# Reordering DVE's and PE's steps in the merged attention of a convolution and expert kernel

### What does this kernel compute?

```python
def _attn(feat):                                  # feat: image, channel, pixel
    a = feat / (jnp.linalg.norm(feat, axis=1, keepdims=True) + EPS_ATTN)
    a = jax.nn.relu(jnp.einsum('bcn,bdn->bcd', a, a))        # Gram matrix, ReLU
    return a / (jnp.sum(a, axis=1, keepdims=True) + EPS_ATTN)
a1 = _attn(xf);  x_5 = einsum('bcd,bdn->bcn', a1, xf)        # first map
a2 = _attn(x_0); x_6 = einsum('bcd,bdn->bcn', a2, xf)        # second map
y = _cbr(x_0 + x_5 + x_6, w6)                     # 1x1 convolution, scale, ReLU
x = x + y
t = t + experts(_ln_t(t))                         # layer norm, logits, best of 8 experts
```

### Which lines change?

In DVE's step, `scale_features(c)` moves from behind `add_residual(c - 1)` to the head of the step, ahead of `add_products(c - 1)`. In PE's step, both pairs of Grams of chunk c+1 move ahead of the convolution of chunk c-1 and of both transposes. No instruction is added or removed, and buffers and semaphores stay as they are.

```diff
@@ TensorE, step(c)
                 if chosen is not None:
                     rank_tiles(1, chosen, len(batch_tiles(chosen)))
+                if c + 1 < CHUNKS:
+                    gram_pair(c + 1, 0)
+                    gram_pair(c + 1, 1)
                 if 1 <= c <= CHUNKS:
                     conv_tiles(c - 1)
-                if c + 1 < CHUNKS:
-                    gram_pair(c + 1, 0)
                 if ready is not None:
                     turn_tokens(ready, 0)
-                if c + 1 < CHUNKS:
-                    gram_pair(c + 1, 1)
-                if ready is not None:
                     turn_tokens(ready, 1)
@@ VectorE, step(c)
                 new, turned_k, chosen = (batch_at(c, lag) for lag in (2, 4, 5))
+                if c < CHUNKS:
+                    scale_features(c, c % 2)
                 if 1 <= c <= CHUNKS:
                     add_products(c - 1)
                 if chosen is not None:
                     place_best(choice, 1, chosen, batch_tiles(chosen))
                 if 1 <= c <= CHUNKS:
                     add_residual(c - 1)
-                if c < CHUNKS:
-                    scale_features(c, c % 2)
-                elif turned_k is not None:
+                if c >= CHUNKS and turned_k is not None:
                     choose(turned_k)
                 if new is not None:
                     scale_tokens(new)
```

### What did one profiled run look like?

The page is one execution under the profiler, slowest core; times in us unless marked ns, Lnnn a source line. Parts: engine busy times, 40 slices in busy tenths (PEclk is TensorE's granted clock), DMA queues, the critical chain, the costliest instruction groups (busy, mean ns, idle before and its releaser), DMA issues.

```text
span 845.6 us, 18635 instructions
## 1 busy us (share of the span) xinstructions
PE 626.9 (74%) x4431; PEld 532.1 (63%) x4432; DVE 464.7 (55%) x1677; ACT 440.0 (52%) x1590; POOL 409.2 (48%) x546
## 2 busy tenths in 40 slices
PE   3788840069999998077999928888887751799994
PEld 2566630069999998033445527777777651799993
DVE  4488752037777777699314452355655534255562
ACT  2566621059988987044612325355656420466662
POOL 4057777747878888565100001014444443266663
PEclk9756555579999999578999966799999865799997
DMA  6711112123333332654101137012223142333330
GB/s 239 207 37 56 55 52 81 54 64 90 95 92 90 88 89 63 220 174 153 65 1 43 44 112 238 30 39 78 96 95 118 39 162 103 96 107 103 102 98 9
DMA packets 71805, 79.94 MB, mean 95 GB/s; under 512 B 11844, under 2 KB 57800, under 8 KB 71492
## 3 DMA queue, kind: packets, MB, share of 16 engines
q1 hardware_dynamic: 61044, 55.95, 22.2%
q0 software_dynamic: 10704, 23.33, 8.2%
HBM read 43.36 MB, written 36.34 MB: 94 GB/s over the span
## 4 chain that ended last, share of the span: by engine, by line
PE 22%; issue 17%; POOL 8%; DVE 6%; DMA 2%; ACT 2%; SPq 1%; DVEq 0%; POOLq 0%; ACTq 0%
PE ps L1085 5%; PE ps L1101 5%; POOL expert_slots L599 3%; POOL gu_y L609 3%; PE ps L1172 2%; PE ps L1174 1%; PE ps L1206 1%; POOL out L638 1%; PE ps L1207 1%; DVE H L1611 1%; PE ps L1179 1%; DVE X L1591 1%; PE ps L1248 1%; DMA attention_xf<-HT_A 1%; DMA travel<-expert_results 1%
## 5 line engine op out<-in xcount | busy, mean ns | idle before, releaser
L1085 PE MATMUL ps<-xT,uT 128*128 128x128 f32 x1288 | 174.8, 280 | 0.4
L1085 PEld LDWEIGHTS ps<-xT,uT 128*128 128x128 f32 x1288 | 159.9, 195 | 3.1 <-issue 2.5
L634 POOL DMA_INDIRECT expert_results<-O,dest x105 | 107.4, 1023 | 31.6 <-issue 26.8
L609 POOL TENSOR_TENSOR gu_y<-catB,ginv 128x392 f32<-128x392 f32 x16 | 24.6, 1534 | 201.8 <-DVE ginv L1662 201.8
L1077 PE MATMUL ps<-ident,XB 128*128 128x128 f32 x161 | 45.1, 280 | 69.6 <-DMA XB<-expert_slots 69.6
L1248 PE MATMUL ps<-gu_y,gram_dn 128*128 128x98 f32 x512 | 77.8, 325 | 24.4 <-POOL gu_y L609 24.4
L1248 PEld LDWEIGHTS ps<-gu_y,gram_dn 128*128 128x128 f32 x512 | 75.6, 239 | 27.4 <-issue 27.4
L1530 DVE SCALAR_TENSOR_TENSOR hid<-ps,uT,gate 128x128 f32<-128x128 f32 x210 | 63.9, 346 | 49.4 <-ACT gate L787 48.2
L770 ACT ACTIVATE xT<-ps 128x128 f32<-128x128 f32 x161 | 45.5, 283 | 74.9 <-PE ps L1077 63.2
L793 ACT ACTIVATE hid<-ps,uT 128x128 f32<-128x128 f32 x224 | 63.9, 368 | 34.9 <-PE ps L1085 34.9
L589 POOL DMA_INDIRECT expert_slots<-travel,pos x56 | 53.8, 960 | 50.9 <-DVE pos L1428 34.1
(11 more groups left out here) (276 smaller groups left out, 1315.5 us busy)
## 6 DMA issues: line engine op xcount, KB each, us to landing
XB<-expert_slots SPq DMA_DIRECT2D x56, 130.0 KB
XB<-expert_slots SPq DMA_DIRECT2D x105, 66.0 KB
travel<-expert_results SPq DMA_DIRECT2D x14, 448.0 KB, 4.5
tokens<-X SPq DMA_DIRECT2D x7, 448.0 KB, 5.4
travel<-attention_x SPq DMA_DIRECT2D x32, 98.0 KB
travel<-attention_xf SPq DMA_DIRECT2D x32, 98.0 KB
gu_y<-in_wtab SPq DMA_DIRECT2D x1, 3088.0 KB, 16.5
X<-in_x SPq DMA_DIRECT2D x1, 2688.0 KB, 9.0
```

The source lines that it names most:

```text
L634: po.indirect_dma_start(out=results, out_offset=bass.IndirectOffsetOnAxis(ap=dest[u][:, 0:1], axis=0), in_=O[u % OUT_SLOTS][:, :], in_offs ...
L1085: ins = mm(ps[2 + u % 4][:, c * BLK:(c + 1) * BLK], WB[u % W_SLOTS][:, c * P:(c + 1) * P], xT[u % 2][:, :], start=True, stop=True)
```

### What were the times without the change?

| | before |
|---|---|
| median of 3 runs | 844.18 us |
| profiled execution | 847.37 us, span 845.6 us |
| mean granted TensorE clock | 0.833 |
| PE / DVE / ACT / POOL busy | 74% / 55% / 52% / 48% |
| scalings of the 16 chunks (DVE, L1665) | first at 513.1 us, last at 674.5 us |
| one chunk's product, logits, convolution, at full clock | 3.79, 1.43, 0.91 us |
| one chunk's Grams, at full clock | 600.12 to 602.16 us |
| PE idle ahead of the product, 16 times, until GpSimd's scaling ended | 24.4 us in all |

### Did it help?

Run time went up by 2.8%.

The changed kernel takes 867.54 us (median of 4 runs, 864.62 to 869.67) against 844.53 us before: ratio 1.0279, interval 1.0228 to 1.0329. It is slower by 23.0 us; 10.8 us were forecast (855 us).

A forecast was written before the change was run, and what follows sets the result against it. The prediction took the merged attention (513 to 685 us) to be bound by PE, ACT and DVE releasing each other in turn. Six ranking pairs +22, first four steps -9, end about -1: sum +12, forecast 855 us, range 838 to 870.

The forecast's parts named there:

- The loop runs through the held addition: Merged attention: DVE's addition, its product ready for about 6 us, now waits for the ranking step's ReLUs and delays the convolution.
- Moments later by 1.9 us, ReLUs 12.9 us after the logits: Ranking step: Grams ahead of the convolution delay residual, moments and deviations some 1.9 us; ReLUs end at 12.9, before 12.1.
- +3.6 us per pair, +22 for six: Merged attention: two steps, one with logits and one with ranking, take 23.3 against 19.7 us; six pairs have ranking.
- a stall that didn't happen: DVE's addition in the ranking step probably stalls until GpSimd's scaling is done at 14.9, and ends at 15.7.
- the 6-element operation: The forecast's evidence for the addition's stall: an operation that took 0.93 us beside GpSimd's in the kernel before.
- largest uncertainty: The granted clock: longer gaps on PE may keep more of the merged attention at half clock; no time given.
- The first four steps win 9 us: Start of the merged attention: four steps at half clock and without ranking gain 2 to 3 us each, -9.
- The end wins 1 us: End of the merged attention: the change gains about 1 us.
- The other side (815 us): If ReLUs end well before the product, most PE waits (24.4 for GpSimd, about 15 for addition) vanish; faster by over 1%: 0.14.

### Why was the prediction right in direction and half in size?

**The main cause.** Forecast were 855 us, 10.8 more than before; measured were 867.5, 23.0 more. The change makes work that PE could do at once wait for ACT's last ReLUs of the ranking step, which end late because ACT first waits for moments and choice and then normalises for 2.42 us. It does so twice: DVE's scaling, which needs those ReLUs, went ahead of the addition, and PE's second pair of Grams, which needs them too, went ahead of the convolution. With PE's order of before, putting the addition back ahead of the scaling changed 876.7 us into 823.9. From there, moving one pair of Grams ahead of the convolution gave 843.7 us, and moving both gave 863.1. In one ranking step of the changed kernel PE was busy for 3.0 of 8 us, and went on at half clock. With unused bf16 multiplications as filler in those gaps and the same order the kernel took 853.3 us against 867.5 (ratios to the kernel before 1.0108 and 1.0279). In the six pairs of steps from the fourth to the sixteenth product 24.3 us were lost: about 16 to the order alone and about 8 to more half clock than before, by the estimate that a pair of the kernel before takes 19.65 us at full clock, and one of the changed order 22.2 to 22.6.

**The loop runs through the held addition: right, but it was one of two holds.** Forecast was an addition that waits for the ReLUs though its product has been ready for long. In one ranking step of the changed kernel the product ends near 634.7, the ReLUs' at 641.05 and the addition at 642.43. On chip, two orders that differ only in whether the addition or the scaling goes first in DVE's step, with PE's order as before, took 876.7 us (scaling first) and 823.9 (addition first). What the forecast left out is that PE's second pair of Grams, now ahead of the convolution, waits for the same ReLUs (2.95 us in that step) and holds the convolution by itself. With both changes in place and only the addition put first again, it ran at 590.13 and the convolution still came at 596.42; the kernel took 863.1 us. With the filler, at full clock, the addition is the later of the two: the convolution waited the last 0.20 us for it.

**Moments later by 1.9 us, ReLUs 12.9 us after the logits: right.** In the same step the logits end near 628.4 and the ReLUs at 641.05, 12.7 us later. That PE's order alone costs 5.2% (890.4 us) shows that this half is no bystander.

**+3.6 us per pair, +22 for six: close, by two errors that offset each other, which is luck.** Measured: +24.3. The order alone gave 22.2 us per pair (with the filler, at full clock) and not 23.3, so about 16 us for six pairs and not 22. Most of the difference, about 0.8 us per pair, is a stall that didn't happen: the addition beside GpSimd's scaling. It was forecast to start when GpSimd is done, and it ran at once in 0.83 us while GpSimd's scaling ran (641.81 us on), as against 0.82 us alone. What it was judged by, the 6-element operation that took 0.93 us and ended as GpSimd's did (0.17 us in the changed kernel, where GpSimd's scaling ran at another time), takes both its inputs from SBUF; the addition takes one from SBUF and one from PSUM. The Trainium skill says it so ("SBUF — State Buffer", "SBUF: two separate sides"): the port pair that DVE and GpSimd share is locked by a DVE operation in a two-port mode, or by one with two SBUF inputs against a GpSimd operation that reads SBUF. The trace agrees in these two cases. It doesn't test a third: DVE's own scaling, also with both inputs in SBUF, starts about 0.05 us before GpSimd's (641.76 and 641.81), and GpSimd's scaling takes 1.52 to 1.56 us every time, so that no row shows it alone.

GpSimd's scaling beside the 6-element operation (before, 603.19 to 604.12 us) and beside the addition (after, 642.43 to 643.26 us):

```profile
602.58 1.53 POOL L609 TENSOR_TENSOR gu_y<-catB,ginv 128x392 f32<-128x392 f32 x1 [4.66 <-DVE ginv L1662]
```

```profile
641.81 1.54 POOL L609 TENSOR_TENSOR gu_y<-catB,ginv 128x392 f32<-128x392 f32 x1 [8.60 <-DVE ginv L1660]
```

The other error is the clock: both kernels' pairs were summed at full clock. After, they got 0.69 to 0.87, before 0.92 to 1.00. The forecast named the clock as its largest uncertainty and put no time to it; it was worth about 8 us of the difference.

**The first four steps win 9 us: this is the step that failed.** Forecast were 2 to 3 us for each of four steps at half clock; their grant before was 0.75 (513 to 550 us). The fourth product came 2.0 us earlier, and 1.1 of these were there at the first product already, which the change doesn't explain: from the first to the fourth product it took 36.18 us against 37.01, so 0.8 us won. Two things were overlooked. The second product started at 527.42 against 527.74, since PE's Grams of the third chunk had to wait for their data and now hold the convolution up as well: PE waited 2.32 us for the DMA of the map just ahead of them (522.67 us). And the step ahead of the fourth product is the first with normalisation and transposes, so it is on the long loop already: from third to fourth product 14.8 us against 12.8, which gave back half of the 4.0 us won until then. What the early scaling can bring in these steps shows with the addition ahead of it and PE's order as before: first to fourth product 31.2 us, so 5.8 us won, less than 9 still. PE's wait in the changed kernel:

```profile
522.67 0.37 PE L1228 MATMUL ps<-travel 49*128 49x128 f32 x1 [2.32 <-DMA travel<-attention_x]
```

**The end wins 1 us: wrong, it won nothing.** From the sixteenth product on both take 169.4 us. In sum: -9 + 22 - 1 = +12 was forecast, -2 + 24.3 + 0 = +22.3 came, with 7 of the 10 us missing in the first steps.

**The other side (815 us) had a sound part.** The waits for GpSimd did go (24.4 to 0.2 us). Those for the addition, put at about 15 us, were 7.7 us in the kernel before (nine waits from 510 to 690 us); the trace lists the same waits again for PE's weight loads, with 8.7 us. And with the scaling early but behind the addition, and PE's order kept, that gain stays: 823.9 us, ratio 0.9723, pairs of 18.05 us against 19.65. What made the change slower was where the early work was put.

### What carries over to other kernels?

An engine that runs its list in order passes its wait on to all that stands behind. Before moving a step ahead of another, look up what each waits for and when that comes; work that is ready goes first, the work with the later input right behind it. Here that one swap on DVE, with PE's order as before, was worth 53 us. If two moves wait for the same late event, test them apart and in both orders: neither alone was better than both here (1.0521 and 1.0341 against 1.0279), and undoing one of them can bring little (with the addition put back first, and Grams still ahead, 1.0187 against 1.0279). And price a new gap on PE twice, once as the wait and once as the half clock of what follows; and take from the comparison what half clock the kernel before already pays.

### What did the runs show of the hardware?

- The granted clock fell from 1.00 to 0.50 within a stretch in which PE was busy for 3.0 of 8 us, with no single gap above 3.0 us. It was still 0.50 from 648 to 652, though PE was busy for 7.3 of the 8 us from 642 to 650; from 654 on it was 1.00. Filler on PE in the gaps kept it at 1.00 there and made the kernel 14 us faster with more instructions. The Trainium skill ("TensorE: Matmul & The Clock Gate", "What's actually happening") says that the throttled state is the default and that activity releases it; the filler run agrees, with 22.2 us per pair against 23 to 26.
- Pairs at full clock came within 0.3 us of what was worked out for them beforehand in three orders (18.1 and 18.05; 19.0 and 19.23; about 22.5 without the stall, and 22.2). The larger misses stood in pairs below full clock (26.05 us at 0.76, where 22.2 was expected).
- DVE's addition with one operand in PSUM ran in 0.83 us beside GpSimd's scaling, where a DVE operation on 6 elements with both operands in SBUF ended only with GpSimd's, after 0.93 us.
